# A selective-scan block on eight cores: B broadcast in fp32 from the projection, C by DMA from memory, silu as one ScalarE function

## The chip, the cores and the metric

The kernel runs on one Trainium2 chip, as one program on its 8 cores. Each image of 4 is shared by 2 cores; the second of a pair works on the image turned by 180 degrees, with the weights turned accordingly, so that both run the same instructions. The metric is the time of the slowest core in microseconds (us). Engines are called as in the profile: PE is TensorE's matmul, PEld its weight load, DVE VectorE, ACT ScalarE, POOL GpSimd, SP SyncE with its DMA queue.

## What is computed

Only layer 0 of the reference's four layers is touched. For an image of 96 channels and 64 x 64 pixels, cut in windows of 8 x 8 (so 64 windows, each a sequence of L = 64):

```python
x_act = silu(gamma * (x - mean) / sqrt(var + EPS) + beta)
xc, z = split(ln(h) @ in_proj_w)                 # 192 channels each
xc = silu(conv3x3_depthwise(xc) + conv_b)
xs = [x0, x1, reversed x0, reversed x1]          # K = 4 directions, rows or columns first
x_dbl = einsum(xs, x_proj_w)                     # per direction: 6 ranks, N = 16 of B, N = 16 of C
delta = softplus(dt_w @ ranks + dt_b)
h = h * exp(delta * A) + (delta * u) * B         # the scan, for each of 16 states
y = sum over states of h * C  +  D * u
y = ln(y over the directions' sum) * silu(z) @ out_proj_w
return x + alpha * (h_in + y)
```

Behind it a sparse convolution and two layers of attention and feed-forward on tokens follow (the token block), which the change leaves as they are.

## The kernel before, in words

`space_block` works on 8 chunks of T = 512 columns (8 windows each). In a chunk there are NS = 32 steps: 4 directions times 8 pairs of states. 192 channels in two states are 3 tiles of 128 partitions: a tile holds 64 channels for state n in its lower half and the same for state n + 8 in its upper half. A step s runs through five engines:

- TensorE broadcasts a row of B (`choose_b`, line 405) and a row of C (line 394) over the partitions: a matmul of a 0/1 matrix `sel_b` with `rows`, in which the projection is held as three bf16 parts (high, middle, low) on 96 partitions. There is one bank for B and one for C.
- ScalarE makes the decays exp(delta A) (`decays`, 568, three passes, two sets of buffers) and copies C from its bank to `c_all` (`copy_c`, 582, three slots).
- VectorE multiplies delta u with B (L748, the "drive", tiles 0 and 1 together, then 2) and scans (L761, likewise).
- GpSimd multiplies the states with C (L852), in place in `hs`, six slots.
- TensorE folds the two halves of the weighted states into the sums `y_a` and `y_b` (`add`, 413), LAG = 3 steps later; the tile for `y_b` is folded for two steps together, after each odd one.

A step's B matmul can start when the drive of the step before is done, as there is one bank; it has the time of the two scans.

Beside the steps each engine does the work of other chunks. A table written by hand, `STEPS_OF` (line 80), says after which step each part comes, in each engine's own order: `prep` of the next chunk (MEAN and VAR for the one after it: layer norm; CONV_A and CONV_B: nine taps each, in three parts; RANK and PROJ: the projection; GATE_A and GATE_B: z), `dt` 0 to 5 (delta and delta u of directions and halves, sent to `dd` by DMA), `post` of the chunk before. Engines are in order: what stands behind a waiting instruction waits too. All prep, dt and post matmuls share one bank, `work`, and `take_bank` (442) makes each wait until the last one's reader is done. For a chunk c:

- `silu` (588) on ScalarE is four passes: a copy of the bank to `pre`, exp(-x), ln(1 + ..), exp(-..) to `sig`, all in one table of functions, and GpSimd multiplies `pre` and `sig` (868 to 885), for the convolutions twice, by rows and by columns. The bank is free after the second pass.
- PROJ: ScalarE copies to bf16 (625), VectorE subtracts (780), ScalarE copies the rest (628), GpSimd subtracts again (890), SyncE copies the three parts to `rows` in 12 DMAs (`copy_rows`, 320).
- MEAN: matmul at L453, centring on VectorE at L766. `post` 0: mean matmuls at L509 and L510, centring at L786 and L787.
- SyncE's order is written out at 357 to 373: `copy_unit` (331) for each dt, `copy_rows`, `load_prep`, `store`, `load_post`.

Before step 0 the list `START` (107) runs the preparation of chunk 0 with nothing beside it.

Of the kernel before, what the change touches and what calls it, by code (L numbers as in the profile page):

```python
# [19 lines left out]
PS = 8  # L20
# [22 lines left out]
CRING = 3  # L43
# [40 lines left out]
        ("prep", RANK): (18,), ("prep", PROJ): (19,), ("dt", 0): (20,), ("dt", 1): (22,),  # L84
# [5 lines left out]
        ("prep", RANK): (18,), ("prep", PROJ): (19, 20), ("dt", 0): (21,), ("dt", 1): (23,),  # L90
# [3 lines left out]
        ("dt", 0): (None,), ("dt", 1): (None,), ("post", 0): (6,), ("post", 1): (10,), ("prep", PROJ): (19,),  # L94
# [3 lines left out]
        ("dt", 2): (1, 1, 2, 3), ("prep", CONV_A): (5, 5), ("dt", 3): (6, 6, 7, 8), ("dt", 4): (9, 9, 10, 11),  # L98
        ("post", 1): (12, 13), ("prep", CONV_B): (15, 15), ("dt", 5): (16, 16, 17, 18),
        ("prep", PROJ): (21,), ("dt", 0): (22, 22, 23, 24), ("dt", 1): (24, 24, 25, 26), ("prep", GATE_A): (27,),  # L100
        ("prep", GATE_B): (28,), ("prep", VAR): (30,),
# [9 lines left out]
def chunk_of(c, what, n):  # L111

    if what == "post":
        return c - 1
    if what == "dt":
        return c + 1 if n < 2 else c
    return c + 2 if n in (MEAN, VAR) else c + 1


def space_block(nc, d, image, chunks):  # L120

    with ExitStack() as ctx:
# [7 lines left out]
        sel_b = sb("sel_b", [96, N, 128], BF16)  # L130
# [22 lines left out]
        pre = sb("pre", [128, 2, T])  # L153
        sig = sb("sig", [128, 2, T])
# [4 lines left out]
        parts = sb("parts", [128, 3, T], BF16)  # L159
        rows = sb("rows", [96, K, T], BF16)  # L160
# [8 lines left out]
        yln = sb("yln", [128, T])  # L169
# [3 lines left out]
        rest = yln  # L173
        ysq = pre
# [24 lines left out]
        c_bank = ps("c_bank", [128, T])  # L199
# [12 lines left out]
        b_ready, c_ready, y_added = sem("b_ready"), sem("c_ready"), sem("y_added")  # L212
        decay_ready, c_copied = sem("decay_ready"), sem("c_copied")
# [6 lines left out]
        rows_copied = [sem(f"rows_copied{k}") for k in range(K)]  # L220
# [4 lines left out]
        act_silu = lambda i: (7, 11, 18, 22)[i]  # L225
        ACT_RANK, ACT_HIGH, ACT_MID = 12, 13, 14
        PA = 22

        DVE_CENT, DVE_REST = 1, 2
        PD = DVE_REST  # L230

        POOL_PAD, POOL_LOW, POOL_GATES = 1, 6, 8
        pool_conv = lambda t: 1 + 2 * (t + 1)
        PP = POOL_GATES
# [7 lines left out]
        COPIES, ROWS = 4 * 16, 3 * 16  # L242
# [10 lines left out]
        def bank_of(c, n):  # L253

            return c_bank if c == 0 and n in (CONV_B, RANK) else work
# [6 lines left out]
        def run(name, main, work_part):  # L262

            beside = PARTS[name]
            for what, c, n in START:
                for part in range(len(STEPS_OF[name].get((what, n), ()))):
                    work_part(what, c, n, part)
# [14 lines left out]
        def _(sp):  # L282
# [8 lines left out]
            for dst, src in ((w_proj_a[:, :, :, :], d["w_proj"][0:DA]), (w_proj_b[0:DB, :, :, :], d["w_proj"][DA:DN]),  # L291
                             (w_proj_b[DB:128, :, :, :], d["w_proj"][DA:DN]), (one_row[:, :], d["one_row"]),
                             (w_dt[:, :, :], d["w_dt"]), (a_neg[:, :, :, :], d["a_logs"]), (sel_b[:, :, :], d["sel_b"]),
# [26 lines left out]
            def copy_rows(c, directions):  # L320

                sp.wait_ge(prep_pool, at(c, PP, POOL_LOW))
                sp.sem_inc(unit_seen, 1)
                for k in directions:
                    if c:
                        sp.wait_ge(c_ready, at(c - 1, NS, NPAIRS * (k + 1)))
                    for part in range(3):
                        sp.dma_start(rows[32 * part:32 * part + 32, k, :],
                                     parts[32 * k:32 * k + 32, part, :]).then_inc(rows_copied[k], 16)
# [20 lines left out]
            load_prep(1)  # L350
            sp.wait_ge(field_cleared, 16)
            copy_rows(0, (0,))
            copy_unit(0, 0)
            copy_unit(0, 1)
            copy_rows(0, (1, 2, 3))
            load_prep(2)
            for c in range(chunks):
                for v in range(2, NV):
                    copy_unit(c, v)
                if c + 1 < chunks:  # L360
                    copy_rows(c + 1, (0, 1))
                    copy_unit(c + 1, 0)
                    copy_rows(c + 1, (2,))
                    copy_unit(c + 1, 1)
                if c + 3 < chunks:
                    load_prep(c + 3)
                if c:
                    store(c - 1)
                    load_post(c)
                if c + 1 < chunks:  # L370
                    copy_rows(c + 1, (3,))
# [4 lines left out]
        def _(pe):  # L376
# [6 lines left out]
            def main(c, s):  # L383
# [4 lines left out]
                k, n = STEPS[s]  # L388
# [59 lines left out]
            def prep(c, n, part):  # L448
# [90 lines left out]
        def _(act):  # L539
# [16 lines left out]
            def main(c, s):  # L556
# [9 lines left out]
                copy_c(c, s)  # L566
# [15 lines left out]
            def copy_c(c, s):  # L582
                if s >= CRING or c:
                    act.wait_ge(weighted, at(c, NS, s - CRING + 1))
                act.wait_ge(c_ready, at(c, NS, s + 1))
                act.activation(c_all[:, at(c, NS, s) % CRING, :], c_bank[:, :], ACT.Copy).then_inc(c_copied, 1)  # L586

            def silu(c, i):
# [5 lines left out]
                if i >= 2:  # L594
                    act.wait_ge(prep_pool, at(c, PP, pool_conv(i - 2)))
                elif i == 0 and c:
                    act.wait_ge(prep_pool, at(c - 1, PP, POOL_GATES))
                elif i == 1 and c >= 2:
                    act.wait_ge(post_full, at(c - 2, 3, 2))
# [226 lines left out]
        def _(pool):  # L826
# [28 lines left out]
            def work_part(what, c, n, part):  # L855
# [7 lines left out]
                elif what == "prep" and n in (GATE_A, GATE_B):  # L863
                    t, m = n - GATE_A, (DA, DB)[n - GATE_A]
                    pool.wait_ge(prep_act, at(c, PA, act_silu(2 + t)))
                    if c >= 2:
                        pool.wait_ge(post_pool, at(c - 2, GATED, GATED))
# [666 lines left out]
```

## Time and profile before

| | us |
|---|---|
| median of 3 runs | 1626.13 (1625.76 to 1629.17) |
| the profiled run | 1625.25 |
| its span, slowest core | 1623.5 (the cores: 1615.9 to 1623.5) |
| VectorE busy | 1416.4, 87% |
| GpSimd busy | 1267.0, 78% |
| TensorE busy | 1218.7, 75% |
| ScalarE busy | 1006.0, 62% |
| first scan starts | 83.97 |

The span is what the hardware profiler saw from the first to the last instruction of the slowest core. Busy time is the union of an engine's instructions. VectorE's instructions overlap a little, so two scans with a mean of 2.27 and 1.19 us take 3.39 together. In timelines a line can stand for several instructions (x2, x3); an fp32 matmul appears as two instructions. "[2.11 <-PE work L453]" means that the engine was idle for 2.11 us before, and that this line ended the wait.

### The profile page before, as it was taken

To read this page: it belongs to the slowest core of one execution; us is meant where nothing else is said; L and a number is where in the kernel's file an instruction comes from. 1 tells how busy PE (TensorE), PEld (TensorE's weight loads), DVE (VectorE), ACT (ScalarE), POOL (GpSimd) and SP (SyncE) were. 2 spreads that over 40 slices of the span, in tenths; PEclk is the share of its full clock that TensorE was granted. 3 is DMA by queue.
4 is the path that set the end of the run, shared out by engine and by line. 5 is a ranking of instruction groups with operands and counts; after the bars stand their busy time and mean duration, and the time that the engine had idled before them with its cause. 6 is when DMAs were issued, how large, how long until landed. Compare 5 with 4: busy or idle time off the path is not lost. (4 is left out here: it accounts for less than half of the span.)

```text
span 1623.5 us, 12406 instructions; the slowest of 8 cores (1615.9 to 1623.5 us)
## 1 busy us (share of the span) xinstructions
PE 1218.7 (75%) x3330; PEld 327.2 (20%) x3330; DVE 1416.4 (87%) x1266; ACT 1006.0 (62%) x1703; POOL 1267.0 (78%) x573
## 2 busy tenths in 40 slices
PE   4677778877877787877877788778877676662986
PEld 1122112211221121211221122112211111110432
DVE  2199999999999999999999999999999999934374
ACT  3476667666566757675766666667676665422583
POOL 3289998989799989988898888998989888631352
PEclk9678768886888678877987788877886876765997
DMA  5212121212112212121121212121212121002000
GB/s 143 57 36 52 31 55 34 52 26 59 35 33 48 46 28 52 26 59 39 29 49 31 67 27 52 32 55 34 52 26 59 34 41 38 1 5 56 1 1 20
DMA packets 28544, 65.72 MB, mean 40 GB/s; under 512 B 7701, under 2 KB 12153, under 8 KB 28346
## 3 DMA queue, kind: packets, MB, share of 16 engines
q1 hardware_dynamic: 28474, 64.93, 17.5%
q8 instruction: 27, 0.44, 0.1%
q14 instruction: 43, 0.35, 0.1%
HBM read 8.81 MB, written 2.55 MB: 7 GB/s over the span
## 5 line engine op out<-in xcount | busy, mean ns | idle before, releaser
L852 POOL TENSOR_TENSOR hs<-hs,c_all 128x1536 f32<-128x1536 f32 x256 | 882.7, 3448 | 160.3 <-DVE hs L761 142.3
L761 DVE TENSOR_TENSOR_SCAN hs<-decay,drive 128x1024 f32<-128x1024 f32 (+1 forms) x512 | 866.6, 1731 | 0.8 <-ACT decay L579 0.8
L579 ACT ACTIVATE decay<-dd,a_neg 128x504 f32<-128x504 f32 x768 | 491.9, 703 | 309.4 <-DVE hs L761 309.0
L748 DVE TENSOR_TENSOR drive<-dd,b_bank 128x1024 f32<-128x1024 f32 (+1 forms) x512 | 461.0, 944 | 16.5 <-PE b_bank L411 16.0
L425 PE MATMUL y_a<-hs,fold 128*64 128x512 f32 x1024 | 356.2, 782 | 4.3 <-POOL hs L852 3.9
L411 PE MATMUL b_bank<-rows,sel_b 96*128 96x512 bf16 x256 | 119.4, 467 | 233.7 <-DVE drive L748 231.2
L425 PE MATMUL y_b<-hs,fold 128*64 128x512 f32 x512 | 186.1, 816 | 0.0
L394 PE MATMUL c_bank<-rows,sel_b 96*128 96x512 bf16 x256 | 117.7, 460 | 68.3 <-ACT c_all L586 65.5
L586 ACT ACTIVATE c_all<-c_bank 128x512 f32<-128x512 f32 x256 | 147.6, 576 | 16.8 <-PE c_bank L394 16.6
L466 PE MATMUL work<-pad,w_tap 97*128 97x512 f32 x270 | 155.2, 722 | 2.9 <-POOL pad L861 2.9
L411 PEld LDWEIGHTS b_bank<-rows,sel_b 96*128 96x128 bf16 x256 | 25.3, 99 | 525.8 <-DVE drive L748 452.9
L425 PEld LDWEIGHTS y_a<-hs,fold 128*64 128x64 f32 x1024 | 58.8, 157 | 119.7 <-issue 106.5
L466 PEld LDWEIGHTS work<-pad,w_tap 97*128 97x128 f32 x270 | 62.1, 231 | 65.3 <-issue 64.1
L425 PEld LDWEIGHTS y_b<-hs,fold 128*64 128x64 f32 x512 | 48.2, 181 | 110.6 <-issue 108.6
L498 PE MATMUL work<-dts,w_dt 32*128 32x512 f32 (+1 forms) x96 | 68.2, 797 | 2.7 <-DVE yln L780 1.5
L394 PEld LDWEIGHTS c_bank<-rows,sel_b 96*128 96x128 bf16 x256 | 25.9, 101 | 213.9 <-ACT c_all L586 144.3
L649 ACT ACTIVATE ex<-work 128x512 f32<-128x512 f32 x48 | 28.4, 592 | 58.8 <-PE work L498 32.8
L898 POOL TENSOR_TENSOR low<-low,ex 128x512 f32<-128x512 f32 x46 | 58.3, 1268 | 1.0
L906 POOL TENSOR_TENSOR stage<-stage,xs 128x512 f32<-128x512 f32 x46 | 58.7, 1275 | 0.0
L903 POOL TENSOR_TENSOR stage<-stage,low 128x512 f32<-128x512 f32 x46 | 58.5, 1272 | 0.0
L900 POOL TENSOR_TENSOR stage<-lg,stage 128x512 f32<-128x512 f32 x46 | 58.4, 1270 | 0.0
L1369 POOL TENSOR_TENSOR xa<-xa,tok_rs 96x512 f32<-96x512 f32 x16 | 20.7, 1297 | 44.3 <-ACT tok_rs L1298 44.3
(182 smaller groups left out, 1121.5 us busy)
## 6 DMA issues: line engine op xcount, KB each, us to landing
dd<-stage SPq DMA_DIRECT2D x192, 256.0 KB, 4.4
rows<-parts SPq DMA_DIRECT2D x96, 32.0 KB, 1.9
image<-in_x SPq DMA_DIRECT2D x4, 384.0 KB, 7.4
act_scratch<-hs SPq DMA_DIRECT2D x1, 1536.0 KB, 7.9
hact<-act_scratch SPq DMA_DIRECT2D x8, 192.0 KB, 2.6
hprep<-act_scratch SPq DMA_DIRECT2D x7, 192.0 KB, 2.4
strips<-field_scratch SPq DMA_DIRECT2D x4, 286.0 KB, 5.3
tokens_out<-tok_out SPq DMA_DIRECT2D x4, 192.0 KB, 2.2
```

The lines of the kernel that those rows point to most:

```text
L394: pe.matmul(c_bank[:, :], sel_b[:, NPAIRS + n, :], rows[:, k, :], start=True, stop=True).then_inc(c_ready, 1)
L411: pe.matmul(b_bank[:, :], sel_b[:, n, :], rows[:, k, :], start=True, stop=True).then_inc(b_ready, 1)
L425: return pe.matmul(dst, fold[:, :], src, start=s < 1 + (t == TILES - 1), stop=t < TILES - 1 and s == NS - 1, skip_group_check=True)
L466: i = pe.matmul(bank[:, :], w_tap[:, t, m, :], pad[:, :, m // 3:m // 3 + PS, m % 3:m % 3 + PS], start=m == 0, stop=m == 8)
L498: pe.matmul(work[:, :], w_dt[ranks, v, :], dts[ranks, :], start=True, stop=True).then_inc(dt_full, 1)
L579: i = act.activation(dst[:, :, lo:hi], src[:, :, lo:hi], ACT.Exp, scale=a_neg[:, k, t, n:n + 1])
L586: act.activation(c_all[:, at(c, NS, s) % CRING, :], c_bank[:, :], ACT.Copy).then_inc(c_copied, 1)
L748: dve.tensor_tensor(drive[:, tiles, :], dd[:, place_no(c, k) % PLACES, tiles, 1, :], b_bank[:, :].rearrange("p (o t) -> p o t", o=1).broad ...
L761: dve.tensor_tensor_scan(dst, dec, drv, 0.0, ALU.mult, ALU.add).then_inc(scan_done, 1)
L852: pool.tensor_tensor(r, r, c_all[:, at(c, NS, s) % CRING, :].rearrange("p (o t) -> p o t", o=1).broadcast_to([128, TILES, T]), ALU.mult).t ...
L903: pool.tensor_tensor(tile[:, 0, :], tile[:, 0, :], low[:, n % 2, :], ALU.add).then_inc(dt_pool, 1)
L906: pool.tensor_tensor(tile[:, 1, :], tile[:, 0, :], xs[:, c % 2, 2 if kind else k % 2, :], ALU.mult).then_inc(dt_pool, 1)
```

## The change

`c_bank` stays as `spare`, used for chunk 0 alone. `rows`, `parts`, `pre` and `sig` go; `proj` holds the projection in fp32 for two chunks. The B matmul takes it as its moving operand, over the 32 rows of the direction. The projection is also stored in a scratch in memory, and for each step two DMAs load a row of C over 64 partitions each. The silu passes read the bank and write `xs` and `gate` themselves, between two table loads. SyncE's order comes from the table as well. RANK and PROJ move one step ahead on TensorE, RANK one step and PROJ to step 19 alone on ScalarE.

```diff
-CRING = 3
+CRING = 4
 "tensor":
-        ("prep", RANK): (18,), ("prep", PROJ): (19,), ("dt", 0): (20,), ("dt", 1): (22,),
+        ("prep", RANK): (17,), ("prep", PROJ): (18,), ("dt", 0): (20,), ("dt", 1): (22,),
 "scalar":
-        ("prep", RANK): (18,), ("prep", PROJ): (19, 20), ("dt", 0): (21,), ("dt", 1): (23,),
+        ("prep", RANK): (17,), ("prep", PROJ): (19,), ("dt", 0): (21,), ("dt", 1): (23,),
 "vector":
-        ... ("prep", PROJ): (19,),
 "gpsimd":
-        ("prep", CONV_A): (5, 5), ("prep", CONV_B): (15, 15), ("prep", PROJ): (21,), ("prep", GATE_A): (27,), ("prep", GATE_B): (28,),
+    "sync": {
+        ("late", 0): (3,), ("prep", MEAN): (4,), ("dt", 2): (7,), ("dt", 3): (12,), ("dt", 4): (15,), ("dt", 5): (22,),
+        ("prep", PROJ): (23,), ("dt", 0): (28,), ("dt", 1): (30,),
+    },
...
-            def copy_rows(c, directions):
...
+            def store_c(c):
+                sp.wait_ge(prep_act, at(c, PA, ACT_PROJ))
+                if c >= 2:
+                    sp.wait_ge(weighted, at(c - 2, NS, NS))
+                sp.dma_start(d["crow"][c % 2], proj[:, c % 2, :]).then_inc(crow_out, 16)
+
+            def load_c(c, s):
+                k, n = STEPS[s]
+                slot, turn = at(c, NS, s) % CRING, at(c, NS, s) // CRING
+                if turn:
+                    sp.wait_ge(weighted, at(c, NS, s - CRING + 1))
+                if s == 0:
+                    sp.wait_ge(crow_out, 16 * (c + 1))
+                for half in range(2):
+                    row = 32 * k + N + half * NPAIRS + n
+                    sp.dma_start(c_all[half * DB:(half + 1) * DB, slot, :],
+                                 d["crow"][c % 2, row:row + 1, :].broadcast_to([DB, T])).then_inc(c_loaded[slot], 16)
...
+            run("sync", main, work_part, start=[("prep", 1, MEAN), ("prep", 0, PROJ), ("dt", 0, 0), ("dt", 0, 1)])
...
-                if s or c:
-                    pe.wait_ge(c_copied, at(c, NS, s))
-                pe.matmul(c_bank[:, :], sel_b[:, NPAIRS + n, :], rows[:, k, :], start=True, stop=True).then_inc(c_ready, 1)
...
-                if n == 0:
-                    pe.wait_ge(rows_copied[k], at(c, ROWS, ROWS))
-                pe.matmul(b_bank[:, :], sel_b[:, n, :], rows[:, k, :], start=True, stop=True).then_inc(b_ready, 1)
+                if s == 0:
+                    pe.wait_ge(prep_act, at(c, PA, ACT_PROJ))
+                ranks = slice(32 * k, 32 * k + 32)
+                pe.matmul(b_bank[:, :], sel[ranks, n, :], proj[ranks, c % 2, :], start=True, stop=True).then_inc(b_ready, 1)
...
-                        take_bank(prep_act, at(c, PA, act_silu(t) - 2), bank=bank)
+                        take_bank(prep_act, at(c, PA, act_silu(t)), bank=bank)
...
-                    take_bank(prep_act, at(c, PA, act_silu(2 + t) - 2), bank=bank)
+                    take_bank(prep_act, at(c, PA, act_silu(2 + t)), bank=bank)
...
-                    take_bank(*((prep_act, at(c, PA, ACT_RANK)) if which else (prep_dve, at(c, PD, DVE_REST))), bank=bank)
+                    take_bank(prep_act, at(c, PA, ACT_RANK if which else ACT_PROJ), bank=bank)
...
-                        pe.wait_ge(prep_pool, at(c, PP, pool_conv(1)))
+                        pe.wait_ge(prep_act, at(c, PA, act_silu(1)))
...
-                copy_c(c, s)
...
-                act.activation(pre[0:m, t, :], bank[0:m, :], ACT.Copy).then_inc(prep_act, 1)
-                act.activation(sig[0:m, t, :], bank[0:m, :], ACT.Exp, scale=-1.0).then_inc(prep_act, 1)
-                act.wait_ge(prep_act, at(c, PA, act_silu(i) - 2))
-                act.activation(sig[0:m, t, :], sig[0:m, t, :], ACT.Ln, bias=1.0).then_inc(prep_act, 1)
-                act.wait_ge(prep_act, at(c, PA, act_silu(i) - 1))
-                act.activation(sig[0:m, t, :], sig[0:m, t, :], ACT.Exp, scale=-1.0).then_inc(prep_act, 1)
+                if c >= 2:
+                    act.wait_ge(*((dt_pool, at(c - 2, NV * DT_POOL, NV * DT_POOL)) if i < 2 else
+                                  (post_pool, at(c - 2, GATED, GATED))))
+                act.preload_act_table_set("silu_and_others")
+                if i < 2:
+                    by_rows, by_cols = (slice(0, DB), slice(DB, 128)) if t else (slice(0, 128), slice(0, 128))
+                    act.activation(xs[by_rows, c % 2, 2 * t, :], bank[by_rows, :], ACT.Silu).then_inc(prep_act, 1)
+                    act.activation(xs[by_cols, c % 2, 1 + t, :].rearrange("p (w j i) -> p w i j", w=NP, j=PS),
+                                   bank[by_cols, :].rearrange("p (w i j) -> p w i j", w=NP, i=PS), ACT.Silu).then_inc(prep_act, 1)
+                else:
+                    act.activation(gate[0:m, c % 2, t, :], bank[0:m, :], ACT.Silu).then_inc(prep_act, 1)
+                act.preload_act_table_set("natural_log_exp_and_others")
...
-                    act.activation(parts[:, 0, :], work[:, :], ACT.Copy).then_inc(prep_act, 1)
+                    if c >= 2:
+                        act.wait_ge(b_ready, at(c - 2, NS, NS))
+                        act.wait_ge(crow_out, 16 * (c - 1))
+                    act.activation(proj[:, c % 2, :], work[:, :], ACT.Copy).then_inc(prep_act, 1)
...
-                    dve.tensor_tensor(rest[:, :], work[:, :], parts[:, 0, :], ALU.subtract).then_inc(prep_dve, 1)
...
-                pool.wait_ge(c_copied, at(c, NS, s + 1))
+                pool.wait_ge(c_loaded[at(c, NS, s) % CRING], 32 * (at(c, NS, s) // CRING + 1))
...
-                    pool.tensor_tensor(gate[0:m, c % 2, t, :], pre[0:m, t, :], sig[0:m, t, :], ALU.mult).then_inc(prep_pool, 1)
...
-                    pool.tensor_tensor(parts[:, 2, :], rest[:, :], parts[:, 1, :], ALU.subtract).then_inc(prep_pool, 1)
```

## Rows read from the trace of the kernel before

**Rows 1.** the page: its first line, and TensorE's granted clock in 40 slices

```profile
span 1623.5 us, 12406 instructions; the slowest of 8 cores (1615.9 to 1623.5 us)
...
PEclk9678768886888678877987788877886876765997
```

**Rows 2.** waits of VectorE from 84 to 1445 us: us in total, times, longest

```profile
DVE y L786 <- PE work L510: 19.3, 7, 12.5
DVE drive L748 <- PE b_bank L411: 12.6, 7, 2.0
DVE hprep L766 <- PE work L453: 12.4, 6, 2.2
```

**Rows 3.** timeline of VectorE over two steps: start, length, instructions, [idle before <-releaser]

```profile
510.56 1.79 DVE L748 TENSOR_TENSOR drive<-dd,b_bank 128x1024 f32<-128x1024 f32 x2
...
515.58 1.79 DVE L748 TENSOR_TENSOR drive<-dd,b_bank 128x1024 f32<-128x1024 f32 x2
...
521.17 1.81 DVE L748 TENSOR_TENSOR drive<-dd,b_bank 128x1024 f32<-128x1024 f32 x2
```

**Rows 4.** timeline, steps 25 and 26 of chunk 2

```profile
548.18 0.61 PE L394 MATMUL c_bank<-rows,sel_b 96*128 96x512 bf16 x1 [3.49 <-ACT c_all L586]
...
550.32 1.91 ACT L579 ACTIVATE decay<-dd,a_neg 128x504 f32<-128x504 f32 x3
550.62 0.61 PE L411 MATMUL b_bank<-rows,sel_b 96*128 96x512 bf16 x1
...
553.01 3.39 DVE L761 TENSOR_TENSOR_SCAN hs<-decay,drive 128x1024 f32<-128x1024 f32 x2
...
553.66 0.58 ACT L601 ACTIVATE sig<-work 64x512 f32<-64x512 f32 x1
...
557.44 1.02 PE L453 MATMUL work<-hprep,mean_c 96*96 96x512 f32 x2
...
558.50 0.68 DVE L766 TENSOR_TENSOR hprep<-hprep,work 96x512 f32<-96x512 f32 x1 [2.11 <-PE work L453]
```

**Rows 5.** timeline, dt's matmul at the low and at the high clock

```profile
83.72 2.07 PE L498 MATMUL work<-dts,w_dt 32*128 32x512 f32 x2
...
497.68 1.12 PE L498 MATMUL work<-dts,w_dt 32*128 32x512 f32 x2
```

**Rows 6.** timeline, the steps of CONV_A in chunk 2

```profile
421.27 0.61 PE L411 MATMUL b_bank<-rows,sel_b 96*128 96x512 bf16 x1 [0.83 <-DVE drive L748]
...
421.67 5.33 PE L466 MATMUL work<-pad,w_tap 97*128 97x512 f32 x6
...
430.97 0.39 PE L411 MATMUL b_bank<-rows,sel_b 96*128 96x512 bf16 x1
...
431.40 1.83 DVE L748 TENSOR_TENSOR drive<-dd,b_bank 128x1024 f32<-128x1024 f32 x2 [1.87 <-PE b_bank L411]
```

**Rows 7.** timeline, the second of CONV_B's steps in chunk 2

```profile
484.65 0.39 PE L411 MATMUL b_bank<-rows,sel_b 96*128 96x512 bf16 x1
...
485.48 1.79 DVE L748 TENSOR_TENSOR drive<-dd,b_bank 128x1024 f32<-128x1024 f32 x2
```

**Rows 8.** timeline, a table load and what stands around it

```profile
16.16 5.75 ACT L546 ACTIVATE hs<-image,shift,scale 96x512 f32<-96x512 f32 x8
...
21.93 1.28 ACT L549 ACT_TABLE_LOAD   x1
...
23.22 0.28 ACT L551 ACTIVATE a_neg<-a_neg 128x96 f32<-128x96 f32 x1
```

**Rows 9.** timeline, CONV_B's silu of chunk 0, and the first scan

```profile
48.00 0.60 ACT L600 ACTIVATE pre<-c_bank 128x512 f32<-128x512 f32 x1 [5.35 <-PE c_bank L466]
...
51.82 1.28 POOL L884 TENSOR_TENSOR xs<-pre,sig 64x512 f32<-64x512 f32 x1
...
83.97 3.40 DVE L761 TENSOR_TENSOR_SCAN hs<-decay,drive 128x1024 f32<-128x1024 f32 x2 [0.84 <-ACT decay L579]
```

**Rows 10.** DMA issues: KB each, median us to landing

```profile
dd<-stage SPq DMA_DIRECT2D x192, 256.0 KB, 4.4
```

More of the change, by code:

```diff
@@ L97 @@
     "gpsimd": {
[L98 to L101, printed above, removed]
+        ("dt", 2): (1, 1, 2, 3), ("dt", 3): (6, 6, 7, 8), ("dt", 4): (9, 9, 10, 11), ("post", 1): (12, 13),
+        ("dt", 5): (16, 16, 17, 18), ("dt", 0): (22, 22, 23, 24), ("dt", 1): (24, 24, 25, 26), ("prep", VAR): (30,),
+    },
+    "sync": {
+        ("late", 0): (3,), ("prep", MEAN): (4,), ("dt", 2): (7,), ("dt", 3): (12,), ("dt", 4): (15,), ("dt", 5): (22,),
+        ("prep", PROJ): (23,), ("dt", 0): (28,), ("dt", 1): (30,),
     },
@@ L111, in chunk_of @@
 def chunk_of(c, what, n):
-    if what == "post":
-        return c - 1
+    if what in ("post", "late"):
+        return c - 1 - (what == "late")
     if what == "dt":
@@ L198, in space_block @@
         b_bank = ps("b_bank", [128, T])
-        c_bank = ps("c_bank", [128, T])
+        spare = ps("spare", [128, T])
         drive = ps("drive", [128, TILES, T])
@@ L219, in space_block @@
         unit_seen = sem("unit_seen")
-        rows_copied = [sem(f"rows_copied{k}") for k in range(K)]
         copied = [sem(f"unit{v}_copied") for v in range(NV)]
         ACT_SQ, ACT_LN, ACT_RSTD = 1, 2, 3
[L225 to L234, printed above, removed]
+        act_silu = lambda i: (5, 7, 10, 11)[i]
+        ACT_RANK, ACT_PROJ = 8, 9
+        PA = 11
+        DVE_CENT = PD = 1
+        POOL_PAD = PP = 1
         DT_ACT, DT_RELU, DT_POOL = 6, 2, 4
@@ L253, in bank_of @@
         def bank_of(c, n):
-            return c_bank if c == 0 and n in (CONV_B, RANK) else work
+            return spare if c == 0 and n in (CONV_B, RANK) else work
         def unit_ready(e, c, k):
@@ L260, in unit_ready, with run @@
                 e.wait_ge(copied[v], at(c, COPIES, COPIES))
-        def run(name, main, work_part):
+        def run(name, main, work_part, start=START):
             beside = PARTS[name]
-            for what, c, n in START:
+            for what, c, n in start:
                 for part in range(len(STEPS_OF[name].get((what, n), ()))):
@@ L349, in _, with main, work_part @@
             load_post(0)
[L350 to L371, printed above, removed]
+            def main(c, s):
+                if s is not None:
+                    load_c(c, s)
+            def work_part(what, c, n, part):
+                if what == "late":
+                    store(c)
+                    load_post(c + 1)
+                elif what == "dt":
+                    copy_unit(c, n)
+                elif n == MEAN:
+                    load_prep(c)
+                else:
+                    store_c(c)
+            run("sync", main, work_part, start=[("prep", 1, MEAN), ("prep", 0, PROJ), ("dt", 0, 0), ("dt", 0, 1)])
+            if chunks > 1:
+                store(chunks - 2)
+                load_post(chunks - 1)
             store(chunks - 1)
@@ L619, in prep @@
                     silu(c, n - CONV_A if n <= CONV_B else 2 + n - GATE_A)
[L620 removed]
+                elif n == PROJ:
                     act.wait_ge(prep_full, at(c, USES, PROJ + 1))
[L622 to L628 removed]
+                    if c >= 2:
+                        act.wait_ge(b_ready, at(c - 2, NS, NS))
+                        act.wait_ge(crow_out, 16 * (c - 1))
+                    act.activation(proj[:, c % 2, :], work[:, :], ACT.Copy).then_inc(prep_act, 1)
                 else:
@@ L671, in post @@
                     act.wait_ge(post_dve, at(c, QD, CENTRED))
-                    act.wait_ge(prep_pool, at(c + 2, PP, pool_conv(0)) if c + 2 < chunks else at(chunks - 1, PP, POOL_GATES))
                     if c:
@@ L1404, in layout @@
     twice = lambda a: np.concatenate([a[DA:], a[DA:]], 0)
-    sel_b = np.zeros((96, N, 128), mybir.dt.np(BF16))
-    for part in (0, 32, 64):
-        for r in range(N):
-            row = part + (r // NPAIRS) * N + r % NPAIRS
-            sel_b[row, r, :DB] = 1
-            sel_b[row + NPAIRS, r, DB:] = 1
+    sel = np.zeros((K, 32, NPAIRS, 128), np.float32)
+    for n in range(NPAIRS):
+        sel[:, n, n, :DB] = 1
+        sel[:, NPAIRS + n, n, DB:] = 1
+    sel = sel.reshape(128, NPAIRS, 128)
     proj = np.zeros((DN, K, 2, 32), np.float32)
```

93 lines of the change are left out of this document (14 added, 79 removed).

## The prediction

> **What bounds the kernel now.** I read the page first, for the span and the clock, then the waits of VectorE inside the scan stretch, then timelines around each kind of wait. The span is 1623.5 us and TensorE's granted clock swings between its two levels, 1.2 and 2.4 GHz, in most slices [rows 1]. From 84 to 1445 us VectorE waits 45 us in all, 12.5 of it once, at the end [rows 2]: it is the bound, at 5.02 us a step where nothing is added (510.56 to 515.58), and 5.59 where the subtraction of line 780 sits between (515.58 to 521.17) [rows 3]. 256 steps of 5.02 are 1285 us. So freed time on ScalarE and GpSimd is worth nothing by itself; what counts is a VectorE instruction removed, or one of its waits. All but one of under 1 us are for TensorE: 12.4 us for the mean matmul of MEAN (six times, about 2 each), 12.6 for the B matmul (seven, 2.0 at most), and 19.3 less the closing 12.5, 6.8, for the mean of the post part [rows 2].
>
> What makes MEAN late is not TensorE's load but its order. At step 25 TensorE stands 3.49 us before the C matmul, for ScalarE's copy of the previous C; folds, the B matmul (550.62), GATE_B, and a step later MEAN (557.44), all queue behind it. The scans (553.01, 3.39 long) are over at 556.4, and the centring starts at 558.50 after 2.11 idle [rows 4].
>
> **The change, part by part.**
> VectorE loses eight subtractions (L780), seven inside the scans: 7 x 0.57 = 4.0 us, all on the path [rows 3]. The step before the first scan is counted below.
>
> TensorE loses the C matmul and with it every wait for ScalarE's copy. Step 26 is then: the B matmul at the end of drive 26 (553.0); MEAN as soon as ScalarE's silu of GATE_B frees the bank. That silu: the decays at 550.32 begin about 0.46 later (two table loads of 1.28 [rows 8] and one pass of 0.58 take 3.14 where four passes took 2.39, less the C copy of about 0.5, which no longer overlaps them), end at 552.7, then load and silu to 554.6, against 554.24 for the second pass now [rows 4]. MEAN takes 1.02 at the high clock, to 555.6, about 2 at the low one, to 556.6; VectorE is free at 556.4. I leave 0.1 us each: 12.4 becomes 0.6, a gain of 11.8. Its ends are 0 (another cause keeps it late) and 12.4.
>
> The B matmul becomes fp32 over 32 rows. The nearest operation is dt's matmul of the same shape: two instructions, 2.07 us at the low clock, 1.12 at the high one [rows 5], against 0.61 and 0.39 for B now [rows 6]. In the stream of TensorE such a matmul occupies 1.7 or 0.87 us (six such instructions take 5.33 [rows 6]) where B took half of one instruction, 0.43 or 0.21. So each step has 1.3 or 0.65 us more of B, less the C matmul's 0.43 or 0.21, and the last B comes 0.73 later at the high clock for its longer passage. In a plain step that is covered: B may take until the scans end, 3.3 us after the drive. It isn't covered where the convolution's taps follow B. In CONV_A (steps 1 to 3) B at 421.27, taps from 421.67 for 5.33 and the folds run at the low clock, and the next B at 430.97 is at the high one; VectorE waits 1.87, and five of the seven waits for B are of this place [rows 6]. If the clock rises at the same moment, 1.3 us of extra low work move what follows by half, 0.65; less 0.3 for C, plus 0.73: +1.1, five times +5.5. In CONV_B (11 to 13) the B of 484.65 ends at 485.04, and drive starts at 485.48 unstalled: 0.4 spare [rows 7]. +0.65 - 0.2 + 0.73 - 0.4 = +0.8, seven times +5.5. But TensorE is also busier at the low clock ahead of both blocks, and in these rows its clock rises after busy steps and not in idle ones; if it rises a step sooner both additions are gone and CONV_A's waits too. I take half of each, +2.8 and +2.8. Ends: -12.6 (no wait for B left) and +28 (CONV_B wholly at the low clock, below). The post mean (6.8 us) gains the C wait and loses B's length: 0, between -6.8 and +6.
>
> ScalarE loses 256 C copies, the split's copies and the exp/ln/exp chains, and gets 64 table loads of 1.28 us, 82 us, and 48 silu passes. Per step the dearest place is CONV_A's silu: two loads and two passes, 3.8 us for 2.35, less the copy. Decays have to be ready when the scan starts: at 550.32 + 1.91 + 0.46 = 552.7, the scan starts at 553.01; 0.3 us spare [rows 4]. Hidden, so 0, but nearly bare. After the load at 21.93 the next pass starts at 23.22, 1.29 later, and the load itself starts where the eight passes of 16.16 end, at 21.91 [rows 8]: no gap at either side. The Trainium skill (ScalarE: Activation LUTs, What ACT_TABLE_LOAD costs) puts a switch at 1.28 us of load plus 1.38 us of drain, 2.66 in all; by it 64 switches would be 170 us and the spare at GATE_A gone. The row shows the load alone.
>
> GpSimd loses seven products a chunk and its wait for the copy; it isn't the bound: 0. SyncE gets two broadcast loads of C a step (64 descriptors of 2 KB, 256 KB in both), one 256 KB store a chunk, and loses 96 small copies. A load for step s is released when step s-4 has been weighted and is wanted when the scans of step s end, some three steps or 15 us later. The copies beside it, four of 256 KB, land in 4.4 us [rows 10]. In SyncE's queue a load stands behind copy_unit, store_c and load_prep, which are placed two to four steps after the work that they wait for. Hidden: 0, as long as landing and queue stay under 15 us.
>
> Start: the RANK matmuls wait for GpSimd's product at 51.82, done at 53.1 [rows 9]. There ScalarE's first pass on CONV_B starts at 48.0, when its taps end, and load and two passes give 50.5, 2.6 sooner; the split's subtraction of 0.57 goes too. Against that, two gates with loads on ScalarE (+0.75 each) and the fp32 B at the low clock (2.07 for 0.61). First scan 1.2 us sooner than 83.97, between 0 and 2.7.
>
> Sum: -1.2 - 4.0 - 11.8 + 2.8 + 2.8 = -11.4. The span goes from 1623.5 to 1612.1; the profiled run took 1625.25, 1.75 more than its span, and the median of the runs is 1626.13, 0.9 above it. Forecast 1615.
>
> **The rivals.**
> TensorE stays warm (0.17): more streaming holds the high clock into CONV_A. Then all of VectorE's waits inside go: -1.2 - 4.0 - 12.4 - 12.6 - 6.8 = -37, 1589. For it: the waits for B stand only where taps ran at the low clock. Against: even the fp32 B fills under a fifth of a step. The Trainium skill (TensorE: Matmul & The Clock Gate, What's actually happening) says that the low clock is the default and activity releases it; on that rule this case is the likelier one, and the trace agrees in that the clock swings with the work.
>
> No change (0.15): the bank's release by the silu, behind two table loads, takes the place of the wait for the copy, and MEAN keeps half its wait: -1.2 - 4.0 - 6 + 5.5 + 5.5 = 0, 1626. For it: 554.6 is already late. Against: 1.8 us are left until 556.4.
>
> TensorE becomes the bound at the convolutions (0.12), slower. At the low clock throughout, drive to drive over a block is B 1.7, taps 5.1, folds 3.4 and the last B 2.07, 12.3 us, against 8.3 that drive and scans give: a wait of 4.0 us. If CONV_B falls there in each of seven chunks, +28 less the 17 of the first three terms: 1637. It decides from 2.4 us a chunk on. Against: the clock has risen within one block in both places [rows 6, 7].
>
> A table switch costs twice the load (0.08): 2.6 us more for each silu. At GATE_A 0.3 are spare, so 2.3 are lost, 1.5 more at GATE_B, 1.7 at CONV_A: 5.5 a chunk, seven times 38, less 11: 1653. For it: nothing shows a switch between long passes in the scan stretch. Against: [rows 8]. This is what the skill's 2.66 us would do.
>
> The C loads come late (0.03): each microsecond beyond 15 costs up to a quarter per step, 64 us in all, for four loads are in flight; 1690 and more.
>
> **How the numbers follow.** The forecast has 0.45. Faster by over 0.2% (3.3 us, about what a measurement of this kernel tells from no change): 0.45, 0.17 and a little of the third, 0.65. Within 0.2%: 0.12. Slower: 0.23. The range 1592 to 1636 holds the forecast, no change, most of the warm case and the cheaper half of the TensorE case, about 0.8.
>
> **What would show it.** In the waits of VectorE: MEAN's centring under 0.5 us a chunk (or the third case), the wait for B at CONV_A near 2 and some at CONV_B (or 0 each, the warm case; or 4). B in its new form between 1.1 and 2.1 us. VectorE's wait for decays near 0, table loads of 1.28 with a pass right behind them (else the switch case). GpSimd never waiting for C's DMA. First scan near 82.8. A plain step other than 5.02 us would make the whole sum wrong: then C's DMA or something else slows VectorE itself, which I hold for excluded by nothing but the absence of such a sign.

## The result and the profile after

The changed kernel takes 1685.68 us (median of 4 runs, 1683.46 to 1692.83) where the one before took 1627.65 beside it (1625.76 to 1631.60): a ratio of 1.0361, 95% interval 1.0322 to 1.0399. It is 58 us slower; 1615 was forecast, with 1636 as the upper end of the range. In some executions the cores of one die have a lower clock and the program takes longer; times and ratios from here on leave those executions out.

The page of the kernel after: the span, busy time of the engines, TensorE's granted clock in 40 slices, then, of the groups, B's matmul, GpSimd's weighting by C and the table loads (busy us, mean ns | idle ahead, and what ended it), and C's DMA (KB, median us to landing).

```profile
span 1684.8 us, 12150 instructions; the slowest of 8 cores (1654.6 to 1684.8 us)
...
PE 1367.9 (81%) x3330; PEld 366.2 (22%) x3330; DVE 1416.0 (84%) x1258; ACT 922.9 (55%) x1423; POOL 1198.1 (71%) x517
...
PEclk9678777878778866777787777787687757765997
...
L406 PE MATMUL b_bank<-proj,sel 32*128 32x512 f32 x512 | 365.3, 799 | 214.8 <-DVE drive L733 214.7
...
L824 POOL TENSOR_TENSOR hs<-hs,c_all 128x1536 f32<-128x1536 f32 x256 | 881.9, 3445 | 281.3 <-DVE hs L746 281.3
...
L585 ACT ACT_TABLE_LOAD x32 | 41.1, 1283 | 24.2 <-PE work L461 19.4
...
c_all<-crow_scratch SPq DMA_DIRECT2D x512, 128.0 KB, 4.4
```

The busy time of VectorE stays where it was, and GpSimd's and ScalarE's fell. TensorE's rose by 149 us, and the granted clock did not rise with it: its mean is 0.769 to 0.783 on the cores, after 0.789 to 0.798. The loss must therefore stand in VectorE's waits. From 84 to 1500 us, which is all of the scans (us in total, times, longest; compare [rows 2], less the closing 12.5 there, which the kernel after has behind this window):

```profile
DVE drive L733 <- PE b_bank L406: 66.7, 44, 4.1
DVE y L759 <- PE work L505: 21.7, 7, 4.0
DVE hprep L751 <- PE work L448: 4.2, 6, 0.7
DVE y L765 <- ACT work L669: 0.2, 1, 0.2
```

These are 92.8 us for 32.6: for B 66.7 (44 times) where it was 12.6 (7 times), for the post mean 21.7 where it was 6.8, for MEAN 4.2 where it was 12.4. The last scan ends at 1489.3 after 1430.9, 58 of the 61 us of the span; 60.2 us of waits, less 4.0 of subtraction and 1.6 at the start, make up nearly all of it. None of VectorE's waits is for a decay, and all 281.3 us of idle time ahead of GpSimd's weighting end with a scan, none with C's DMA.

A timeline of the kernel after, at CONV_A of chunk 2 (start, length), against [rows 6]:

```profile
433.14 2.07 PE L406 MATMUL b_bank<-proj,sel 32*128 32x512 f32 x2 [0.97 <-DVE drive L733]
...
435.14 5.49 PE L461 MATMUL work<-pad,w_tap 97*128 97x512 f32 x6
...
440.56 1.98 PE L420 MATMUL y_a<-hs,fold 128*64 128x512 f32 x4
...
442.32 1.92 PE L420 MATMUL y_b<-hs,fold 128*64 128x512 f32 x4
...
444.17 1.31 PE L406 MATMUL b_bank<-proj,sel 32*128 32x512 f32 x2
...
445.52 1.83 DVE L733 TENSOR_TENSOR drive<-dd,b_bank 128x1024 f32<-128x1024 f32 x2 [4.12 <-PE b_bank L406]
```

From 433.14, where B starts, to 445.5 TensorE never stops. In that time VectorE has one step's scans, a drive and the next scans to do, 8.3 us, and waits 4.12 for the next B. The same chunk at CONV_B and at the post mean, timelines of TensorE and of VectorE:

```profile
463.98 1.12 PE L406 MATMUL b_bank<-proj,sel 32*128 32x512 f32 x2 [1.46 <-DVE drive L733]
465.03 2.06 PE L504 MATMUL work<-y,mean_d 128*128 128x512 f32 x2
467.02 2.07 PE L505 MATMUL work<-y,mean_d 64*128 64x512 f32 x2
...
493.58 2.07 PE L406 MATMUL b_bank<-proj,sel 32*128 32x512 f32 x2 [4.01 <-DVE drive L733]
495.58 5.49 PE L461 MATMUL work<-pad,w_tap 97*128 97x512 f32 x6
```

```profile
469.13 0.69 DVE L759 TENSOR_TENSOR y<-y,work 128x512 f32<-128x512 f32 x1 [1.90 <-PE work L505]
...
504.81 1.83 DVE L733 TENSOR_TENSOR drive<-dd,b_bank 128x1024 f32<-128x1024 f32 x2 [2.96 <-PE b_bank L406]
```

Both means (2.06 and 2.07 where the high clock gives 1.12) and CONV_B's taps (5.49) run at the low clock; before, CONV_B cost nothing in this chunk [rows 7]. The windows of the same kernel show what the clock does (busy time of PE, PEld, DVE, ACT, POOL, with counts; granted clock; DMA share; GB/s):

```profile
430.50:436.00 5.50, 4.53 (x7) 1.00 (x4) 5.50 (x5) 5.00 (x9) 3.45 (x1) 0.50 0.45 83
436.00:441.50 5.50, 5.50 (x10) 1.68 (x10) 5.40 (x5) 1.93 (x3) 5.03 (x3) 0.50 0.29 89
441.50:447.00 5.50, 5.50 (x14) 1.78 (x11) 1.48 (x2) 2.66 (x5) 5.47 (x3) 0.72 0.36 43
```

In 436.00 to 441.50 TensorE is busy for all of 5.50 us, after 4.53 of 5.50, and the granted clock is 0.50, its low level, throughout. What runs there are the taps and the first folds; B's matmul lies just ahead of them. The kernel before has such a stretch too, at the same place (windows):

```profile
420.00:425.24 5.24, 4.41 (x8) 1.86 (x7) 5.24 (x5) 4.43 (x9) 3.67 (x2) 0.50 0.03 6
425.24:430.48 5.24, 5.24 (x12) 1.11 (x10) 4.29 (x4) 1.83 (x4) 5.24 (x4) 0.50 0.00 2
```

### The profile page after: what moved, and what is told of

It is laid out like the page before. It is cut to its first block and busy times, and to the rows that moved or that the text cites. A ratio compares the mean times of both kernels' runs of the same rounds, so it can differ in the third digit from the quotient of the medians.

```text
span 1684.8 us, 12150 instructions; the slowest of 8 cores (1654.6 to 1684.8 us)
## 1 busy us (share of the span) xinstructions
PE 1367.9 (81%) x3330; PEld 366.2 (22%) x3330; DVE 1416.0 (84%) x1258; ACT 922.9 (55%) x1423; POOL 1198.1 (71%) x517
## 5 line engine op out<-in xcount | busy, mean ns | idle before, releaser
L824 POOL TENSOR_TENSOR hs<-hs,c_all 128x1536 f32<-128x1536 f32 x256 | 881.9, 3445 | 281.3 <-DVE hs L746 281.3
L406 PE MATMUL b_bank<-proj,sel 32*128 32x512 f32 x512 | 365.3, 799 | 214.8 <-DVE drive L733 214.7
L420 PE MATMUL y_a<-hs,fold 128*64 128x512 f32 x1024 | 368.9, 783 | 3.3 <-POOL hs L824 3.3
L406 PEld LDWEIGHTS b_bank<-proj,sel 32*128 32x128 f32 x512 | 91.8, 223 | 497.9 <-DVE drive L733 424.4
L420 PE MATMUL y_b<-hs,fold 128*64 128x512 f32 x512 | 182.0, 761 | 0.0
L461 PE MATMUL work<-pad,w_tap 97*128 97x512 f32 x270 | 169.2, 776 | 2.9 <-POOL pad L833 2.9
L420 PEld LDWEIGHTS y_a<-hs,fold 128*64 128x64 f32 x1024 | 63.1, 161 | 266.1 <-issue 186.9
L493 PE MATMUL work<-dts,w_dt 32*128 32x512 f32 (+1 forms) x96 | 64.7, 760 | 1.9 <-ACT stage L635 1.2
L1309 POOL TENSOR_TENSOR x<-xf,tok_rs 96x512 fp8e5<-96x512 f32 x12 | 15.8, 1320 | 49.4 <-ACT tok_rs L1242 49.4
L833 POOL TENSOR_TENSOR pad<-hprep,lg 96x512 f32<-96x512 f32 x8 | 10.2, 1270 | 53.9 <-ACT lg L605 53.9
```

The lines of the kernel that those rows point to most:

```text
L406: pe.matmul(b_bank[:, :], sel[ranks, n, :], proj[ranks, c % 2, :], start=True, stop=True).then_inc(b_ready, 1)
L420: return pe.matmul(dst, fold[:, :], src, start=s < 1 + (t == TILES - 1), stop=t < TILES - 1 and s == NS - 1, skip_group_check=True)
L461: i = pe.matmul(bank[:, :], w_tap[:, t, m, :], pad[:, :, m // 3:m // 3 + PS, m % 3:m % 3 + PS], start=m == 0, stop=m == 8)
L493: pe.matmul(work[:, :], w_dt[ranks, v, :], dts[ranks, :], start=True, stop=True).then_inc(dt_full, 1)
L824: pool.tensor_tensor(r, r, c_all[:, at(c, NS, s) % CRING, :].rearrange("p (o t) -> p o t", o=1).broadcast_to([128, TILES, T]), ALU.mult).t ...
```

## The experiments

Ratios are to the kernel before, run beside each on the same chip, with the 95% interval. Each kernel is the changed one with one edit, unless said otherwise.

**Which part costs?** First the parts apart. The kernel before with the silu part of the change alone:

```diff
-                act.activation(sig[0:m, t, :], bank[0:m, :], ACT.Exp, scale=-1.0).then_inc(prep_act, 1)
...
+                act.preload_act_table_set("silu_and_others")
...
+                act.preload_act_table_set("natural_log_exp_and_others")
...
-                        take_bank(prep_act, at(c, PA, act_silu(t) - 2), bank=bank)
+                        take_bank(prep_act, at(c, PA, act_silu(t)), bank=bank)
```

> The kernel before with the silu part of the change alone; B and C stay bf16 matmuls. Theory 1 (fp32 B over 32 rows is the whole loss, silu is hidden): 1620 to 1630, VectorE's waits near the 45 us of before. Rival (table loads cost, hidden in the change by TensorE's waits): 1640 or more, with waits of VectorE for decays.

1636.32 us, 1.0057 (1.0042 to 1.0072): slower, and between the two expectations, so both missed. The decays are hardly waited for (2.3 us). Its waits of VectorE, from 84 to 1440 us:

```profile
DVE y L783 <- PE work L508: 21.8, 7, 4.4
DVE hprep L763 <- PE work L451: 9.8, 6, 2.3
DVE drive L745 <- PE b_bank L409: 9.8, 7, 2.0
DVE hs L758 <- ACT decay L577: 2.3, 8, 0.8
```

The post mean has 21.8 where [rows 2] has 6.8. Its timeline shows the chain: the silu holds the one bank `work` longer, so ScalarE's copy of C, and the C matmul on TensorE, come later, and B and the mean stand behind it.

```profile
277.58 1.12 PE L496 MATMUL work<-dts,w_dt 32*128 32x512 f32 x2 [1.06 <-ACT xs L599]
...
281.30 0.61 PE L392 MATMUL c_bank<-rows,sel_b 96*128 96x512 bf16 x1 [2.60 <-ACT c_all L584]
...
285.45 0.61 PE L409 MATMUL b_bank<-rows,sel_b 96*128 96x512 bf16 x1
...
288.83 0.69 DVE L783 TENSOR_TENSOR y<-y,work 128x512 f32<-128x512 f32 x1 [4.45 <-PE work L508]
```

Then the change without its B part: C by DMA and the silu passes, but B from three bf16 parts as before, and once more with B's matmul writing `b_bank` and `spare` in turn.

```diff
-                pe.matmul(b_bank[:, :], sel[ranks, n, :], proj[ranks, c % 2, :], start=True, stop=True).then_inc(b_ready, 1)
+                pe.matmul(b_bank[:, :], sel[:, n, :], rows[:, k, :], start=True, stop=True).then_inc(b_ready, 1)
```

```diff
-                pe.matmul(b_bank[:, :], sel[:, n, :], rows[:, k, :], start=True, stop=True).then_inc(b_ready, 1)
+                pe.matmul((b_bank, spare)[g % 2][:, :], sel[:, n, :], rows[:, k, :], start=True, stop=True).then_inc(b_ready, 1)
```

> The change without its B part: B stays a bf16 matmul over 96 rows of the three-way split, C comes by DMA, silu is one function. Theory 1: the C wait on TensorE is gone and nothing is added, so the forecast gain appears, 1600 to 1612, as in the recorded sum without its two convolution terms and without the 4.0 us of the subtraction. Rival (C by DMA costs): 1626 or more.

> b_kept with B in two banks in turn. Theory 1: what is left of waits for B goes, 1590 to 1598; it beats both kernels.

1599.38, 0.9845 (0.9809 to 0.9881), and 1594.09, 0.9802 (0.9788 to 0.9817). The waits of the first, inside the scans:

```profile
DVE drive L767 <- PE b_bank L435: 3.1, 2, 1.6
DVE y L800 <- PE work L534: 3.0, 3, 1.3
DVE hs L780 <- ACT decay L602: 0.8, 1, 0.8
```

MEAN's wait is gone, B's is down to 3.1 and the post mean's to 3.0. So two of the three parts together gain 27 us, more than the whole forecast, and the B part added to them costs 86. The C part alone and the B part alone were not run.

**Why is the fp32 B dear?** It could be its length, the single bank, or the clock. The dtype first: one bf16 copy of the projection, made by ScalarE, still 32 rows (the two lower parts of B are left out); then the same with all 128 rows, where B is the sum of the four directions' rows, another computation with the same number of columns.

```diff
-                pe.matmul(b_bank[:, :], sel[ranks, n, :], proj[ranks, c % 2, :], start=True, stop=True).then_inc(b_ready, 1)
+                pe.matmul(b_bank[:, :], sel[ranks, n, :], proj16[ranks, c % 2, :], start=True, stop=True).then_inc(b_ready, 1)
```

```diff
-                pe.matmul(b_bank[:, :], sel[ranks, n, :], proj16[ranks, c % 2, :], start=True, stop=True).then_inc(b_ready, 1)
+                pe.matmul(b_bank[:, :], sel[:, n, :], proj16[:, c % 2, :], start=True, stop=True).then_inc(b_ready, 1)
```

> The change, with the B matmul over a single bf16 copy of the projection (one more ScalarE pass a chunk; the two lower parts of B's split are left out). Theories 1 and 2, fp32's length on TensorE is the cause: waits for B under 15 us, time 1595 to 1615. Theory 3: above 1660, since C by DMA and the silu stay.

> bf16_32 (1608, clock 0.75) with all 128 partitions read by the bf16 B matmul (sum of the four directions' rows; lower parts left out). Theory 1: the clock rises to 0.78 to 0.82, time 1593 to 1603. If only fp32's length at the low clock matters: equal to bf16_32.

1608.09, 0.9874 (0.9839 to 0.9908), at a clock of 0.745 to 0.769, and 1607.73, 0.989 (0.9875 to 0.9905), at 0.753 to 0.781. A short B matmul makes the low clock harmless: the waits for B are 9.3 us in the first. The second misses its expectation of 1593 to 1603; with a short B the rows change neither clock nor time by much.

The bank: fp32 and 32 rows, two banks, so that a B may start while the drive before it reads the other.

```diff
-                if s or c:
-                    pe.wait_ge(driven, at(c, NS, s))
+                g = at(c, NS, s)
+                if g >= 2:
+                    pe.wait_ge(driven, g - 1)
...
+                pe.matmul((b_bank, spare)[g % 2][:, :], sel[ranks, n, :], proj[ranks, c % 2, :], start=True, stop=True).then_inc(b_ready, 1)
```

> The change, with B in two banks in turn (the spare bank of chunk 0 is the second), so that the B matmul waits for the drive before last and can run a step ahead. Theories 1 and 2, B doesn't fit in the time of the two scans where taps follow it: the waits for B (66.7 us) fall below 10, those for MEAN and the post mean stay near 25, time about 1610. Theory 3, C's DMAs or ScalarE's table loads: above 1660.

1620.96 (10 runs, 1606.61 to 1629.09), 0.9946 (0.9919 to 0.9974). The clock stays low, 0.766 to 0.813 over the cores, but the waits for B fall to 23.2 (20.6 and 2.6 by bank) on the slowest core. One more step of lead takes 65 us away. That is less than was expected (waits for B under 10, about 1610).

**The clock.** The B matmul takes 2.07 or 1.12 us whether its operands lie on 32, 64 or 128 partitions. Three kernels differ in how many rows it reads, at one bank: 32 (the change), 64 with zeros in the weights for the direction that isn't wanted, and 128. The last has no zeros for the other directions, so its B is their sum, another computation of the same length.

```diff
-                ranks = slice(32 * k, 32 * k + 32)
-                pe.matmul(b_bank[:, :], sel[ranks, n, :], proj[ranks, c % 2, :], start=True, stop=True).then_inc(b_ready, 1)
+                ranks = slice(64 * (k // 2), 64 * (k // 2) + 64)
+                pe.matmul(b_bank[:, :], sel[ranks, k % 2, n, :], proj[ranks, c % 2, :], start=True, stop=True).then_inc(b_ready, 1)
```

> The change with the B matmul over 64 rows, those of two directions, with zeros in the 0/1 matrix for the other one, so that B is the same as in the change. Theory 1 (the rows that a matmul uses count for the clock): between the change (1686, clock 0.77) and full_rows (1611, clock 0.88), 1630 to 1660, clock 0.80 to 0.84. Rival (full_rows was fast for another reason, such as that the four row groups' weights load otherwise): 1680 or 1611, one of the two.

```diff
-                pe.matmul(b_bank[:, :], sel[ranks, n, :], proj[ranks, c % 2, :], start=True, stop=True).then_inc(b_ready, 1)
+                pe.matmul(b_bank[:, :], sel[:, n, :], proj[:, c % 2, :], start=True, stop=True).then_inc(b_ready, 1)
```

> The B matmul reads all 128 partitions of the projection and of the 0/1 matrix instead of the 32 of its direction (so B is the sum of the four directions' rows, another computation at the same number of columns and passes). Theory 1, TensorE is the bound because a matmul over 32 rows fills its time and yet leaves the clock low: the share of the high clock rises, mean granted clock from 0.77 to 0.85 or more, VectorE's 66.7 us of waits for B fall below 35, time 1640 or less. Theory 2, only the longer time of the fp32 B counts, on whatever rows: unchanged, 1680 to 1690, clock 0.77. Theory 3, the DMA traffic of C slows all: unchanged too.

| rows of the fp32 B | us | ratio | granted clock, cores (profiled run) | waits for B |
|---|---|---|---|---|
| 32 (the change) | 1685.68 | 1.0361 (1.0322 to 1.0399) | 0.769 to 0.783 | 66.7 |
| 64 | 1642.79 (1642.10 to 1654.79) | 1.0123 (1.0083 to 1.0163) | 0.828 to 0.836 | 46.9 |
| 128 | 1602.12 (1600.67 and 1603.57) | 0.9837 (0.9806 to 0.9868) | 0.874 to 0.883 | 11.7 |

The same place as above in the kernel with 128 rows, timeline and windows:

```profile
414.89 2.07 PE L405 MATMUL b_bank<-proj,sel 128*128 128x512 f32 x2 [1.16 <-DVE drive L732]
...
416.76 3.90 PE L460 MATMUL work<-pad,w_tap 97*128 97x512 f32 x6
...
422.45 1.12 PE L405 MATMUL b_bank<-proj,sel 128*128 128x512 f32 x2
...
423.62 1.83 DVE L732 TENSOR_TENSOR drive<-dd,b_bank 128x1024 f32<-128x1024 f32 x2 [0.46 <-PE b_bank L405]
```

```profile
415.00:420.50 5.50, 5.50 (x8) 2.12 (x8) 5.50 (x5) 4.28 (x8) 3.92 (x2) 0.63 0.33 83
420.50:426.00 5.50, 5.50 (x17) 1.92 (x16) 5.04 (x5) 3.00 (x5) 5.50 (x4) 1.00 0.32 92
```

B begins at the low clock here too, but the clock rises within the taps (3.90 us for 5.49; with 64 rows they take 4.86 at this place) and VectorE waits 0.46. Over the three kernels the waits fall as the clock rises, and the clock rises with the rows.

A further kernel was written to issue every table load twice, but its trace has 64 loads, as many as without the edit. What ran is the kernel with 128 rows once more, 1600.30 and 1616.98 us, and it says nothing of switches.

```diff
+                act.preload_act_table_set("silu_and_others")
```

Its expectation was:

> full_rows with each of the 64 table loads issued twice, so every silu takes 2.6 us longer on ScalarE (B is the sum of the four directions' rows, as in full_rows). If the prediction's chain at the gates is right (0.3 us spare there, 5.5 us a chunk), 38 us above full_rows' 1611, near 1649, with waits of VectorE for decays. If ScalarE has more room than that: under 1625.

Both remedies together:

```diff
+                pe.matmul((b_bank, spare)[g % 2][:, :], sel[:, n, :], proj[:, c % 2, :], start=True, stop=True).then_inc(b_ready, 1)
```

> Two banks for B and all 128 rows read (B is again the sum of four directions' rows). Theory 1: the clock rises here too, the post mean's 21.7 us of waits fall as well, time about 1595, 10 to 15 us below two_banks. Theory 2: equal to two_banks within 3 us.

1587.81, 0.9750 (0.9731 to 0.9769); VectorE's waits for B inside the scans are down to one of 0.3 us. This is 33 us below the kernel with two banks alone, where 10 to 15 were expected.

**All rows, with B's values unchanged.** Two 64-column matmuls side by side, whose weights are one column of 0 and 1 repeated 64 times; then with two banks (`(b_bank, spare)[g % 2]` for `b_bank`, as above).

```diff
-                pe.matmul(b_bank[:, :], sel[ranks, n, :], proj[ranks, c % 2, :], start=True, stop=True).then_inc(b_ready, 1)
+                for h in range(2):
+                    i = pe.matmul(b_bank[h * DB:(h + 1) * DB, :], sel[:, s, h:h + 1].broadcast_to([128, DB]), proj[:, c % 2, :],
+                                  start=True, stop=True, skip_group_check=True)
+                i.then_inc(b_ready, 1)
```

> The change with B computed from all 128 partitions without changing its values: two matmuls of 64 columns of weights each, one for each half of the bank, whose 0/1 column (one element per partition and step, repeated) picks one row. They should run side by side as the folds do. Theory 1: as full_rows, near 1611, clock near 0.88. If the two halves run one after the other: slower than the change, 1700 or more.

> The same with B in two banks in turn. Theory 1: as the run with both edits, 1588; it beats both kernels and b_kept_two (1594).

1606.57 (1597.10 to 1609.17), 0.9864 (0.9828 to 0.9899), and 1588.46 (1587.13 to 1593.47), 0.9774 (0.9754 to 0.9793). The second beats both kernels, the one before by some 37 us and the changed one by 97. The first's clock is 0.867 to 0.888 and its waits for B are 17.9 us, near to those of the 128-row kernel. Here the weights do hold zeros for the other directions and B is that of the change, so neither the zeros nor another B made the clock of the 128-row kernel high. Its B in the groups by form:

```profile
L406 PE MATMUL b_bank<-proj,sel 128*64 128x512 f32 x1024 | 315.2, 697 | 279.7 <-DVE drive L735 279.2
```

**What was held to be hidden.** Every C row loaded a second time, to a tile that nobody reads:

```diff
+                    sp.dma_start(again[half * DB:(half + 1) * DB, g % 2, :],
+                                 d["crow"][c % 2, row:row + 1, :].broadcast_to([DB, T])).then_inc(again_in[g % 2], 16)
```

> halves_two (1591) with every C row loaded a second time into a tile that nobody reads: 128 MB of C instead of 64, four DMA issues a step. Theory 1, the transfers are hidden: within 5 us of 1591, GpSimd waits for no DMA. Theory 3, C's DMA traffic or SyncE's queue was part of the change's loss: 1610 or more, and waits of GpSimd for c_all.

1587.76 against 1588.46 without it, 0.9753 (0.9717 to 0.9788): no cost, and GpSimd waits for no DMA inside the scans. The queue is at 62.7% and the load that is used still lands in 4.2 us (the page's DMA parts):

```profile
q1 hardware_dynamic: 106970, 197.80, 62.7%
...
c_all<-crow_scratch SPq DMA_DIRECT2D x512, 128.0 KB, 4.2
```

And two more table loads ahead of each silu, on the version with B kept in bf16 and two banks:

```diff
                 act.preload_act_table_set("silu_and_others")
+                act.preload_act_table_set("natural_log_exp_and_others")
+                act.preload_act_table_set("silu_and_others")
```

> b_kept_two (1594, no waits inside but 0.8 us) with four table loads for each silu instead of two: the silu table, the other one, the silu table again, so that none is merged; 2.6 us more on ScalarE per silu, 64 loads more. The prediction's chain (0.3 us spare at GATE_A) gives 5.5 us a chunk, 38 in all: 1630, with waits of VectorE for decays. Theory 1 with ScalarE well covered: under 1605. What a load costs is read too: 1.28 us each with nothing between, or more.

1641.71, 1.0086 (1.0054 to 1.0118), 47.6 us above the same kernel without them, where the prediction's chain gave 38. Timeline of ScalarE and, from the waits, what VectorE then waits for:

```profile
452.50 1.28 ACT L615 ACT_TABLE_LOAD   x1
453.79 1.28 ACT L616 ACT_TABLE_LOAD   x1
455.08 1.28 ACT L617 ACT_TABLE_LOAD   x1
456.37 0.60 ACT L620 ACTIVATE xs<-work 128x512 f32<-128x512 f32 x1
456.87 1.09 ACT L621 ACTIVATE xs<-work 128x512 f32<-128x512 f32 x1
```

```profile
DVE hprep L788 <- PE work L478: 29.3, 7, 10.3
DVE hs L783 <- ACT decay L603: 19.6, 9, 2.6
```

## Why the prediction was wrong, point by point

**The step that failed** is the pair of terms for CONV_A and CONV_B, +2.8 and +2.8, with the post mean at 0 and no wait for B added at any other step. The working let the clock rise at the same moment as before, which gave 1.1 and 0.8 us a block, and took half of that because TensorE "is also busier at the low clock" and its clock "rises after busy steps", so perhaps a step sooner. The runs showed another course of the clock. In chunk 2 TensorE is busy without a stop from 433.14, and its instructions keep the lengths of the low clock up to the B of 444.17; the two blocks cost 4.12 and 2.96 us there. A stretch of 5.24 us busy out of 5.24 at 0.50 stood in the trace of the kernel before as well. With B's instruction of the same length over 64 and 128 rows the mean clock is 0.83 and 0.88 for 0.77, and the kernel gets 43 and 84 us back.

For the 5.6 us of the two terms the waits for B grew by 54 (66.7 less 12.6), and the post mean's by 15 (21.7 less 6.8). Added up along VectorE's timeline, 20.7 of the 66.7 stand at CONV_B, 19.3 at CONV_A, 8.5 behind CONV_A's last taps, and 18.2 at other steps, for which the working had nothing.

**The rival that happened** is the third, TensorE bound at the convolutions. Its chain of 12.3 us at the low clock, with a wait of 4.0, is what CONV_A of chunk 2 shows: 12.4 us from B to drive, and 4.12. But that is the longest of these waits; in the other chunks the next B is waited for 0.28 to 2.96 us, and at CONV_B of chunk 2 the clock rises between the two folds. Its price, 1637, was too small all the same, because it let one place of a chunk fall, CONV_B, and held against it that the clock rises within one block. From 445.52 to 577.11 VectorE waits in seven places: 4.12 at CONV_A, 1.42 behind its last taps, 1.90 at the post mean, 2.96 and 0.41 at CONV_B, 0.63 at RANK and 0.70 at MEAN, 12.1 us in all.

The warm rival said 1589 and needed rows it didn't have: with 128 rows the time is 1602.1, and 1587.8 with two banks. That the last is so near is in part luck, since the second bank was no part of that rival. The Trainium skill (TensorE: Matmul & The Clock Gate, What's actually happening) says that activity releases the low clock. The trace agrees in that the clock does rise late in the busy stretch (0.72 in the window from 441.50); as plain busy time, as that rival read it, the trace disagrees: 5.50 us busy of 5.50 at 0.50.

**MEAN's wait**, 12.4 forecast to 0.6, became 4.2, at 0.7 each: the order was read rightly, but B and the late folds of TensorE stand ahead of it. Without the B part it is 0, as reckoned. **The subtraction** (4.0) and **the first scan** (82.36; near 82.8 was forecast) came as reckoned, and a plain step still takes 5.02.

**ScalarE hidden, nearly bare** held: no decay is waited for in the kernel after, and the small spare showed when two more loads (2.57 us) for each silu cost 47.6 us; the chain of the fourth rival gave 38 for 2.6. In that run the decays are waited for (19.6), and more so MEAN's centring (29.3), which the chain did not have. **The silu part by itself** is not free: with the C matmul still in TensorE's order it costs 0.6%, through the post mean. With the C part beside it the post mean's wait is 3.0 us for 21.8, an interaction that the prediction didn't look for, as it priced the parts only together.

**The C loads hidden, GpSimd 0**: held, and double the traffic is hidden too. **The switch**: the pass at 456.37 stands 0.01 us behind the load of 455.08, which takes 1.28, and the loads themselves stand 0.01 us apart. In the kernel after, the load at 459.49 starts 0.01 us behind the end of the pass at 458.38. The Trainium skill (ScalarE: Activation LUTs, What ACT_TABLE_LOAD costs) adds 1.38 us of drain, and the trace disagrees.

What stays open is why the number of rows moves the clock. Only that it does is shown, with B's instruction as long at either level of the clock, and for a long fp32 B alone: with the short bf16 B, 32 and 128 rows gave 1608.1 and 1607.7.

## What to carry to other kernels

Before TensorE gets a longer instruction in a chain between a release and a deadline, work the chain out at the low clock at every place where it recurs, and don't let the added busy time pay for a higher clock. The fp32 broadcast over 32 rows costs the same time as one over 128. Filling the rows with zeros in the weights bought 43 us here with 64 rows, and 79 with 128 rows in two halves; a second bank for the operand that everybody waits for bought 65. Try the parts of a change separately and in pairs: two of these three gain 27 us together, one of them alone loses 10, and the third covers up both.

## What the runs showed of the hardware beyond what was expected

The granted clock depended on how many partitions the fp32 B matmul uses: 0.77, 0.83 and 0.88 at 32, 64 and 128, with 2.07 and 1.12 us per B in each. A silu pass that writes by columns is dearer than one that writes by rows, at the same size: 1.10 us where the prediction took 0.6 for either. The kernel after, timeline of ScalarE:

```profile
456.59 1.28 ACT L585 ACT_TABLE_LOAD   x1
...
457.88 0.60 ACT L588 ACTIVATE xs<-work 128x512 f32<-128x512 f32 x1
...
458.38 1.10 ACT L589 ACTIVATE xs<-work 128x512 f32<-128x512 f32 x1
...
459.49 1.28 ACT L593 ACT_TABLE_LOAD   x1
```

Two 64-column fp32 matmuls on one moving operand run beside each other: 1024 of them, at a mean of 697 ns, hold TensorE for 315.2 us (the group shown above). The 512 matmuls of 128 columns over 128 rows, at about the same clock, hold it for 322.8.
